# Four additions per sorted stage on VectorE, moved to earlier places in the dense job loop

## The diff under test

The additions of the first sorted stage's gathered results stand ahead of job 13 in place of job 16, and the end of that stage ahead of job 15 in place of 18. For the second sorted stage these places are 21 in place of 26, and 23 in place of 28.

```diff
-FIRST_RESULTS = {EXPERTS: 0, EXPERTS + 10: 1}
-FIRST_SUMS = {EXPERTS + 2: 0, EXPERTS + 12: 1}
+FIRST_RESULTS = {13: 0, 21: 1}
+FIRST_SUMS = {15: 0, 23: 1}
```

## The computation

```python
def _L0_ffn_ref(x, ...):
    shared = relu(xt @ sW1 + sb1) @ sW2 + sb2
    probs = softmax(xt @ router_W + router_b)
    top_p, top_i = top_k(probs, 3)
    cw = zeros((n, E)).at[arange(n)[:, None], top_i].set(top_p)
    h = relu(einsum('nd,edh->neh', xt, eW1) + eb1)
    ye = einsum('neh,ehd->ned', h, eW2) + eb2
    routed = einsum('ned,ne->nd', ye, cw)
    return shared + routed
...
h = layernorm(x) * (1 + ca) + sa
x = x + ga * attention(h)
h = layernorm(x) * (1 + cb) + sb
x = x + gb * ffn(h)
```

## The kernel as it stood

| | |
|---|---|
| time, median of three runs | 355.18 us (354.69 to 356.56) |
| time of the profiled execution | 354.68 us, span 352.9 us |
| TensorE busy | 321.9 us, 91% of the span |
| VectorE busy | 159.8 us, 45% |
| ScalarE busy | 285.6 us, 81% |
| GpSimd busy | 83.7 us, 24% |
| chain of waits that ended last, by engine | TensorE 53%, ScalarE 17%, issue 15%, VectorE 11% |
| VectorE busy, 325 to 330 us | 4.22 of 5 us |
| VectorE busy, 335 to 340 us | 3.75 of 5 us |

### Profiler output for the unedited kernel

One profiled execution on the slowest core, in us unless ns is written; L12 is line 12 of the kernel. 1 busy time (PEld: TensorE's weight loads), 2 busy tenths in 40 slices (PEclk: granted clock), 3 DMA queues, 4 the chain that ended last, 5 costly groups with the idle time before them and its releaser, 6 DMA issues.

```text
span 352.9 us, 6925 instructions
## 1 busy us (share of the span) xinstructions
PE 321.9 (91%) x2527; PEld 155.5 (44%) x2527; DVE 159.8 (45%) x577; ACT 285.6 (81%) x281; POOL 83.7 (24%) x106
## 2 busy tenths in 40 slices
PE   3888989999899999989999898999999999999992
PEld 1642222222332323232322222332257997998991
DVE  7895014333252451325262120443055573676885
ACT  2778999999999999999999999999955764443430
POOL 5793000630000000000007667000001004776000
PEclk9999999999999999999999999999999999999998
DMA  6687999624000199930001111248445332112001
GB/s 211 224 322 280 322 341 323 174 89 182 2 1 2 62 312 386 386 140 0 2 3 38 45 39 54 91 115 261 137 119 171 112 118 84 56 53 76 30 2 65
DMA packets 36297, 47.91 MB, mean 136 GB/s; under 512 B 3698, under 2 KB 20388, under 8 KB 36260
## 3 DMA queue, kind: packets, MB, share of 16 engines
q1 hardware_dynamic: 34288, 43.87, 37.3%
q0 software_dynamic: 1536, 3.16, 2.9%
q10 hardware_dynamic: 436, 0.39, 0.4%
HBM read 26.93 MB, written 22.45 MB: 140 GB/s over the span
## 4 chain that ended last, share of the span: by engine, by line
PE 53%; ACT 17%; issue 15%; DVE 11%; DMA 1%; POOL 1%; SPq 0%; ACTq 0%; DVEq 0%
PE acc L1573 17%; ACT prob L780 16%; PE slot L1476 10%; PE slot L1671 5%; PE acc L1671 3%; PE spare L1429 3%; PE slot L1633 2%; PE slot L1623 2%; PE slot L1648 2%; PE slot L1647 2%; PE slot L1649 2%; DVE oT L1064 1%; DMA xz<-in_L_attn_x 1%; DVE att L1318 1%; DVE KK L988 1%
## 5 line engine op out<-in xcount | busy, mean ns | idle before, releaser
L780 ACT ACTIVATE prob<-slot 128x1536 f32<-128x1536 f32 x171 | 233.3, 1498 | 6.3 <-PE slot L1476 5.9
L1573 PE MATMUL acc<-prob,val 128*18 128x512 f32 x1024 | 135.5, 602 | 2.7 <-DVE oT L1064 1.8
L1476 PE MATMUL slot<-QQ,KK 32*128 32x512 f32 (+1 forms) x768 | 92.5, 408 | 9.9 <-ACT prob L780 8.0
L1476 PEld LDWEIGHTS slot<-QQ,KK 32*128 32x128 f32 x768 | 43.7, 186 | 127.6 <-ACT prob L780 93.9
L798 ACT ACTIVATE prob<-slot,bcol 128x512 f32<-128x512 f32 x32 | 21.7, 689 | 29.9 <-PE slot L1649 29.9
L630 POOL TENSOR_TENSOR rstd<-rstd,power 128x4 f32<-128x4 f32 (+1 forms) x6 | 7.5, 1243 | 154.5 <-DVE rstd L903 154.5
L1573 PEld LDWEIGHTS acc<-prob,val 128*18 128x18 f32 x1024 | 17.4, 96 | 31.4 <-issue 28.8
L1064 DVE COPY oT<-acc 128x512 f32<-128x512 f32 x8 | 5.5, 692 | 47.0 <-PE acc L1573 47.0
L1318 DVE SCALAR_TENSOR_TENSOR att<-slot,cwd,att 128x128 f32<-128x128 f32 x78 | 22.0, 344 | 7.3 <-PE slot L1671 7.1
L708 POOL DMA_INDIRECT xs_d<-xtok,line x24 | 23.3, 972 | 7.3 <-issue 6.4
L1671 PE MATMUL slot<-w2g,prob 128*128 128x128 f32 x164 | 22.5, 278 | 0.7 <-DVE att L1318 0.7
(11 more groups left out here) (267 smaller groups left out, 310.5 us busy)
## 6 DMA issues: line engine op xcount, KB each, us to landing
KK<-wcat SPq DMA_DIRECT2D x32, 128.0 KB, 2.0
KK<-kd SPq DMA_DIRECT2D x14, 256.0 KB, 5.5
QQ<-qd SPq DMA_DIRECT2D x14, 256.0 KB, 5.9
KK<-kw SPq DMA_DIRECT2D x14, 256.0 KB, 6.9
xs_d<-ffT SPq DMA_DIRECT2D x1, 2580.0 KB, 13.7
rows<-xs_d SPq DMA_DIRECT2D x10, 258.0 KB, 3.9
ys_d<-prob SPq DMA_DIRECT2D x10, 256.0 KB, 2.0
rows<-in_L_ffn_eW SPq DMA_DIRECT2D x2, 960.0 KB, 8.6
```

The costliest lines, as they stand in the source:

```text
L780: nc.scalar.activation(ring[:, at:at + n * CH], slot[u % 2][:, 0:n * CH], ACT.Exp, scale=SCALE).then_inc(exp_done, 1)
L1476: return mm(dst, KK[n][r, s, c * M:(c + 1) * M], QQ[n][r, lo:hi], start=True, stop=True, tile_position=(32 * q, 0))
L1573: last = mm(acc[32 * q:32 * q + 2 * HV], val[:, b, n // 2, c, q, HV * odd:HV * odd + 2 * HV], prob[:, (G * cl + q) % RING], start=c == 0 a ...
```

## Forecast, written ahead of the run

TensorE was taken to set the pace from 296 to 342 us, VectorE the limit only after the last hidden product. 355.18 - 1.2 for job 28's earlier start, first stage nothing, gave 353.9 us, range 353.1 to 354.9.

## Measured

Run time stayed within half a per cent, down by 0.4%.

With the additions ahead of jobs 13, 15, 21 and 23 the kernel takes 353.93 us (median of 22 runs, 352.78 to 355.51), the kernel before 355.31 us on the same chips (22 runs, 354.45 to 357.21). The ratio is 0.996, 95% interval 0.9948 to 0.9972: 1.4 us or 0.4% faster. The profiled execution took 353.92 us, its span is 352.1 us, against 354.68 and 352.9.

What follows compares the result with a forecast made beforehand.

Steps and rivals of the forecast that it cites:

- Job 28's sum could start 1.2 us earlier: VectorE at job 28: its sum, at 344.52 with no idle time before it, would start near 343.3, gaining 1.2 us.
- The end behind VectorE's last sum doesn't change: From job 28 on: four jobs of 1.15 us on VectorE and the last store, which don't change.
- Slack of 0.45 us a job repays the additions by job 26: Jobs 21 to 26: delays of 0.95 us at 21 and 1.4 at 23 are repaid by 0.45 us slack a job.
- Three sum banks keep TensorE going: With the second stage's additions ahead of jobs 21 and 23, three sum banks keep TensorE from waiting.
- The first stage neither gains nor loses: Additions ahead of 13 and 15 delay job 15's sum about 1.4 us, absorbed by the pause at job 16.
- The gathers are in time: Last gather in before 327.5 us for additions at about 331.7; first stage's twelfth lands near 312, for 316.5.
- The strongest way to the other side: A late gather holds VectorE ahead of job 13 until banks run out; TensorE loses 2 us more than won, 356.5 us.
- A job has eight narrow products: TensorE from 296 to 342 us: three wide and eight narrow products of a job every 1.6 us.

## Afterwards

### Why the prediction was right

Its main point was that the four additions of the second sorted stage (2.8 us of work) cost time only where they stood, ahead of jobs 26 and 28 of 32. There they left VectorE no time to catch up before TensorE ran out of hidden-layer products and its second layers came faster (0.89 us a job) than VectorE can add them (1.16 us a job). That is the main cause of the measured gain, and it was isolated by the length of the dense part, from the start of job 0's sum to the end of VectorE's last one: with only the second stage's additions moved it shortened from 52.94 to 51.72 us; with both moved it took 51.73; with only the first stage's moved it took 52.93. The time fell from 355.31 to 353.93 us, ratio 0.996 (0.9948 to 0.9972).

- **Job 28's sum could start 1.2 us earlier.** It did by 1.22 us, from 344.52 to 343.42 us in a dense part that began 0.12 us later, and with 0.47 us of idle time ahead of it. VectorE's end moved by 1.21 us. The forecast came from this term alone: 355.18 - 1.2 is 353.98, which was put down as 353.9. That the measured median is 353.93 is in part luck. The medians differ by 1.38 us and not by 1.2, and the kernel before came out 0.13 us slower in its 22 runs than in the three that the forecast started from.
- **The end behind VectorE's last sum doesn't change.** VectorE's own part didn't, 4.61 us from job 28 on against 4.60. The rest did: the last store landed 3.6 us after its issue against 3.4, and the span ended 4.07 us after VectorE against 3.78, so the two profiled spans differ by 0.8 us only. The forecast had nothing for this scatter in its sum; its range was wide enough for it.
- **Slack of 0.45 us a job repays the additions by job 26.** It did: VectorE ran without a pause through jobs 21 to 26 and waited 0.46 us at job 27. Job 21's sum was late by 0.90 us (0.95 forecast), job 23's by 1.23 (1.4 forecast). The second was the mis-sized one: the four additions put VectorE back by 2.5 us (1.3 by the first pair, 1.2 by the second) and not by 2.8, because neighbouring instructions overlap in the records. It cost the forecast nothing, as the slack up to job 28 was enough for either. With the second stage's additions left out altogether the stretch from job 16's sum to job 28's was as long as with them, 19.22 us.
- **Three sum banks keep TensorE going.** It had no wait from job 13 to job 30, and lost the 0.72 us wait at job 31 that it had before.
- **The first stage neither gains nor loses.** Right: job 15's sum was 1.27 us late, and the pause before job 16's took it up, with 1.59 us of it still idle.
- **The gathers are in time.** Right: no addition waited for one. By the median of 2.5 us from a gather's issue to its landing, an estimate is that the first stage's last one was in before 312 us, for additions at 316.49, and the second's before 327 us, for 331.70. The strongest way to the other side, a late gather that holds VectorE until the banks run out, didn't come about. Its price doesn't follow from its own terms: 2 us more lost than won is 357.2 us, and not 356.5.
- **A job has eight narrow products.** It has four, one for each 128 tokens, and each stands in the trace as two records. No time in the forecast hangs on it.
- **The store of stage 1, now 8 us earlier, doesn't matter.** The prediction left it out. With it held back until job 28's sum and both stages moved, it was issued at 345.76 us and the kernel still took 353.6 us against 355.21.

The length of an addition was read from the trace of the kernel before. The Trainium skill ("VectorE: DVE Perf Modes", section "The TRN2 errata — SBUF-src ops pay a fixed extra latency per instruction") states (N + 151) / 0.96 GHz for an fp32 `tensor_tensor` addition, and 691 ns at 512 elements; the trace agrees with 0.68 to 0.69 us for the second stage's three additions, and the multiplication among the four took 0.68 us as well.

What stays open is the end behind VectorE. With the second stage's additions moved late, ahead of 28 and 30, VectorE ended 0.86 us later than before, yet the kernel was level with it (ratio 0.9999, 0.9976 to 1.0022). So a shift of VectorE's end doesn't come through to the time in every case, and why not isn't shown. With only the first stage's additions moved the median was 354.58 us against 355.21 (ratio 0.999, 0.9961 to 1.0018) while the dense part stayed as it was.

### What to carry to other kernels

Work that one engine must fit in beside a loop paced by another is free only while enough iterations follow to repay it: divide what it adds by the slack of an iteration (2.5 us by 0.45 us is six jobs) and count back from where the pacing engine's surplus work ends, not from the end of the loop. A long item elsewhere in the loop, like job 16 here, is as good a place. The share of busy time doesn't tell a free place from a paid one; whether the engine has idle time again by the last iterations does.

### What the runs showed of the hardware

**TensorE's clock can halve with no pause of the engine in the profile.** In the profile of the changed kernel with the store of stage 1 held back the granted clock fell to 0.50, the level of 1.2 GHz, right after job 16's second layer; in that of the changed kernel without the second stage's additions it did so right after job 0's. The first of them, in windows (us, busy time of TensorE, its weight loads, VectorE, ScalarE, GpSimd, granted clock, DMA share, GB/s):

```profile
322.00:324.00 2.00, 2.00 (x11) 1.57 (x11) 0.40 (x3) 0.00 (x0) 1.53 (x2) 0.94 0.65 199
324.00:326.00 2.00, 2.00 (x10) 1.81 (x9) 0.65 (x4) 0.69 (x1) 0.00 (x0) 0.50 0.51 162
326.00:328.00 2.00, 2.00 (x12) 1.79 (x12) 1.13 (x4) 0.36 (x1) 0.00 (x0) 0.71 0.00 0
```

TensorE counts as busy in all of it, though the ends of products are modelled. In both cases it had just done the shared expert's job, where products of 16 rows alternate with ones of 128. Each fall cost about 1.6 us (job 16's sum to job 18's took 4.84 us against 3.26). In the other six profiles the clock stayed at 1.00 from 290 to 330 us. Each of the eight has this job twice, so the fall came after 2 of 16, and what brings it on isn't shown. The kernel with only the second stage moved has seven runs between 352.88 and 354.06 us at a mean clock of 0.994 to 0.997 and five between 355.41 and 356.31 at 0.991 or 0.992, as if some executions had a fall more. The profile without the second stage's additions, which has the fall after job 0, fits that: it took 355.19 us at 0.992, where ten of that kernel's runs took 352.92 to 354.58 at 0.995 to 0.998. The other profile with a fall stands less clearly apart (353.24 us at 0.995), so that falls part the runs isn't shown. The Trainium skill ("TensorE: Matmul & The Clock Gate", section "What's actually happening") names the same two levels.

**Alternating products cost more than their number.** The second layer of an ordinary job, four products of 128 rows in eight records, takes 0.89 us on the chain of waits; that of job 16, with four products of 16 rows between the four, took 3.33 us (320.71 to 324.04 in the kernel before). Twice the records took 3.7 times as long. This is the pause on VectorE that made the first stage's move free.

**The last store's landing varies.** Of the same size and place in the program, it landed 3.4 us after its issue in the kernel before, 3.6 in the kernel after, and between 1.9 and 4.0 in the experiments. Its distance from the store ahead of it doesn't explain that: at 1.7 to 1.8 us behind that store the pair's last landing took 2.7 us in one kernel and 4.0 in another. The Trainium skill ("DMA: Bandwidth & Descriptors", section "Latency and other measured facts") names HBM's access latency as the main part of a transfer's fixed cost, and larger when HBM is loaded; no run here shows how loaded it was.
